# The last layer's attention: two buffers for key rows, one-hots placed elsewhere in the order, four tables of maxima

## The diff under test

In the sums, the key rows of each direction get two buffers with a semaphore each, and SyncE loads them three quads ahead, not two. VectorE's work of a quad is put in another order: the turned one-hots of the two directions, which stood together ahead of the quad's sums, and the arguments stand between pairs of sums. Plain one-hots are made three entries ahead, not two (AHEAD), and they lie in the memory of a table that is no longer used. In the maxima, four tables of maxima are raised by turns and joined at the end; the raises go by v, then k, after one wait for all eight reductions.

```diff
-AHEAD = 2
+AHEAD = 3
...
-                    for k in range(2):
-                        for v in range(QUAD):
-                            e = k * QUAD + v
+                    wait(dve, s_max, (q + 1) * 2 * QUAD)
+                    for v in range(QUAD):
+                        for k in range(2):
                             b = held[k][u * QUAD + v]
-                            wait(dve, s_max, q * 2 * QUAD + e + 1)
-                            wait(dve, s_top, q * 2 * QUAD + e)
+                            top, e = tops[2 * (v % 2) + k], k * QUAD + v
+                            wait(dve, s_top, q * 2 * QUAD + 2 * v + k - 3)
                             nc.vector.tensor_tensor(top[:, bass.ds(b, 1)], top[:, bass.ds(b, 1)], gm[:, w, e:e + 1], ALU.max).then_inc(s_top.sem, 1)
...
-        keys = [sb(f"keys{k}", [P, QUAD, SLOTS * P], BF16) for k in range(2)]
+        keys = [sb(f"keys{k}", [P, 2, QUAD, SLOTS * P], BF16) for k in range(2)]
...
-        oh = sb("oh", [P, RING, SLOTS, P])
+        if D.NG >= RING * P:
+            oh = K.ecA[:, 0:RING * P, :].rearrange("p (w n) r -> p w (n r)", w=RING).rearrange("p w (r v) -> p w r v", r=SLOTS)
+        else:
+            oh = sb("oh", [P, RING, SLOTS, P])
...
-                        wait(sp, s_ohT[k], q)
-                        sp.dma_start(keys[k][:, :, :].rearrange("p v e -> p (v e)"),
+                        wait(sp, s_ohT[k], q - 1)
+                        sp.dma_start(keys[k][:, u % 2, :, :].rearrange("p v e -> p (v e)"),
...
-                skewed(sp, n, [(1, load_rows), (2, load)])
+                skewed(sp, n, [(1, load_rows), (3, load)])
...
-                def turned(i, u):
-                    q = i * RING + u
-                    for k in range(2):
-                        wait(dve, s_key[k], (q + 1) * 16)
+                def turned(k):
+                    def run(i, u):
+                        q = i * RING + u
+                        wait(dve, s_key[k][u % 2], (i * (RING // 2) + u // 2 + 1) * 16)
                         wait(dve, s_l, q - 1)
...
-                def sums(i, u):
-                    q = i * RING + u
-                    for e in range(E):
-                        if e + AHEAD < E:
-                            onehots(q, e + AHEAD)
+                def sums(first, end):
+                    def run(i, u):
+                        q = i * RING + u
+                        for e in range(first, end):
+                            if e + AHEAD < E:
+                                onehots(q, e + AHEAD)
...
-                skewed(dve, n, [(2, turned), (1, arguments), (0, sums), (1, first_onehots)], blocks)
+                skewed(dve, n, [(0, sums(0, 2)), (1, arguments), (0, sums(2, 4)), (2, turned(0)), (0, sums(4, 6)), (2, turned(1)), (0, sums(6, E)),
+                                (1, first_onehots)], blocks)
...
-        top = sb("top", [P, NB], F32)
+            tops = l4.enter_context(nc.sbuf_tensor("tops", [P, 4, NB], F32))
...
-            vector_block(nc, counts, "top_start", [("v", lambda e: e.tensor_copy(top[:, :], sd[:, 0, :]))])
+            vector_block(nc, counts, "top_start", [("v", lambda e: e.tensor_copy(tops[:, :, :], bcast(sd[:, 0, :], 1, [P, 4, NB])))])
...
+                ("v", lambda e: e.tensor_tensor(tops[:, 0:2, :], tops[:, 0:2, :], tops[:, 2:4, :], ALU.max)),
+                ("v", lambda e: e.tensor_tensor(tops[:, 0, :], tops[:, 0, :], tops[:, 1, :], ALU.max)),
```

More of the change, by code:

```diff
@@ L1887, with attention_maxima @@
 QUAD = 4
-AHEAD = 2
+AHEAD = 3
 FAR = 2.0 ** 100
-def attention_maxima(nc, counts, D, K, name, XB, YB, score, top):
+def attention_maxima(nc, counts, D, K, name, XB, YB, score, tops):
     W = C + 2
@@ L2083, in attention_sums @@
         part = [ctx.enter_context(nc.psum_tensor(f"{name}_part{u}", [W, 1, P], F32)) for u in range(RING)]
-        s_key = [counts.get(f"expand_keys_loaded{k}0") for k in range(2)]
+        s_key = [[counts.get(f"expand_keys_loaded{k}{u}") for u in range(2)] for k in range(2)]
         s_in = [[counts.get(f"sum_rows_in{k}{u}", k == 0) for u in range(2)] for k in range(2)]
@@ L2097, in load @@
                         at = kr[0:1, 0:1]
-                        wait(sp, s_ohT[k], q)
-                        sp.dma_start(keys[k][:, :, :].rearrange("p v e -> p (v e)"),
-                                     bass.AP(tensor=at.tensor, offset=at.offset + q * (QUAD * SLOTS * P), ap=[[0, P], [1, QUAD * SLOTS * P]])).then_inc(s_key[k].sem, 16)
+                        wait(sp, s_ohT[k], q - 1)
+                        sp.dma_start(keys[k][:, u % 2, :, :].rearrange("p v e -> p (v e)"),
+                                     bass.AP(tensor=at.tensor, offset=at.offset + q * (QUAD * SLOTS * P), ap=[[0, P], [1, QUAD * SLOTS * P]])).then_inc(s_key[k][u % 2].sem, 16)
                 def load_rows(i, u):
@@ L2178, in _ @@
                 held = {}
-                def turned(i, u):
-                    q = i * RING + u
-                    for k in range(2):
-                        wait(dve, s_key[k], (q + 1) * 16)
+                def turned(k):
+                    def run(i, u):
+                        q = i * RING + u
+                        wait(dve, s_key[k][u % 2], (i * (RING // 2) + u // 2 + 1) * 16)
                         wait(dve, s_l, q - 1)
-                        nc.vector.tensor_scalar(ohT[k][:, u % 2, :, :].rearrange("p v e -> p (v e)"), keys[k][:, :, :].rearrange("p v e -> p (v e)"),
+                        nc.vector.tensor_scalar(ohT[k][:, u % 2, :, :].rearrange("p v e -> p (v e)"), keys[k][:, u % 2, :, :].rearrange("p v e -> p (v e)"),
                                                 K.iotac[:, :], None, ALU.is_equal).then_inc(s_ohT[k].sem, 1)
+                    return run
                 def arguments(i, u):
@@ L2206, in first_onehots @@
                         onehots(i * RING + u, e)
-                def sums(i, u):
-                    q = i * RING + u
-                    for e in range(E):
-                        if e + AHEAD < E:
-                            onehots(q, e + AHEAD)
[L2213 to L2217, removed]
+                def sums(first, end):
[4 more added lines that the diff above has]
+                                onehots(q, e + AHEAD)
+                            k, v = e // QUAD, e % QUAD
+                            wait(dve, s_mm, q * E + e + 1)
+                            wait(dve, s_acc, q * E + e)
+                            b = held[k][u * QUAD + v]
+                            nc.vector.tensor_tensor(accT[:, bass.ds(b, 1), :], accT[:, bass.ds(b, 1), :], part[e % RING][:, :, :], ALU.add).then_inc(s_acc.sem, 1)
+                    return run
                 def blocks(i):
@@ L2222, in blocks @@
                                                                            min_val=0, max_val=D.blocks - 1, skip_runtime_bounds_check_because=CLAMPED)[1]
-                skewed(dve, n, [(2, turned), (1, arguments), (0, sums), (1, first_onehots)], blocks)
+                skewed(dve, n, [(0, sums(0, 2)), (1, arguments), (0, sums(2, 4)), (2, turned(0)), (0, sums(4, 6)), (2, turned(1)), (0, sums(6, E)),
+                                (1, first_onehots)], blocks)
         NQs = D.NG // QUAD
         for k in range(2):
-            finished((s_key[k], 16 * NQs), *[(s, (QUAD if k == 0 else 1) * 8 * NQs) for s in s_in[k]], (s_ohT[k], NQs))
+            finished(*[(s, 8 * NQs) for s in s_key[k]], *[(s, (QUAD if k == 0 else 1) * 8 * NQs) for s in s_in[k]], (s_ohT[k], NQs))
         finished((s_acc, 2 * D.NG), *[(s, NQs) for s in (s_l, s_m, s_a, s_z)], *[(s, 2 * D.NG) for s in (s_oh, s_msg, s_mm)])
@@ L2569, in build @@
                 attention_rows(nc, counts, D, K, "ex3", t3, YB3, XB3, dn)
-            vector_block(nc, counts, "top_start", [("v", lambda e: e.tensor_copy(top[:, :], sd[:, 0, :]))])
-            attention_maxima(nc, counts, D, K, "mx3", XB3, YB3, score, top)
+            vector_block(nc, counts, "top_start", [("v", lambda e: e.tensor_copy(tops[:, :, :], bcast(sd[:, 0, :], 1, [P, 4, NB])))])
+            attention_maxima(nc, counts, D, K, "mx3", XB3, YB3, score, [tops[:, m, :] for m in range(4)])
             flat = score[:, :, :, :].rearrange("p k g r -> p (k g r)")
@@ L2575, in build @@
                 ("v", lambda e: e.scalar_tensor_tensor(flat, flat, 0.2, flat, ALU.mult, ALU.max)),
-                ("v", lambda e: e.tensor_tensor(node[:, 0, :], top[:, :], sd[:, 1, :], ALU.add)),
+                ("v", lambda e: e.tensor_tensor(tops[:, 0:2, :], tops[:, 0:2, :], tops[:, 2:4, :], ALU.max)),
+                ("v", lambda e: e.tensor_tensor(tops[:, 0, :], tops[:, 0, :], tops[:, 1, :], ALU.max)),
+                ("v", lambda e: e.tensor_tensor(node[:, 0, :], tops[:, 0, :], sd[:, 1, :], ALU.add)),
                 ("v", lambda e: e.scalar_tensor_tensor(node[:, 0, :], node[:, 0, :], 0.2, node[:, 0, :], ALU.mult, ALU.max)),
```

## The computation

```python
src = concatenate([src0, dst0, loop]); dst = concatenate([dst0, src0, loop])
xt = x @ W
logits = leaky_relu(s_node[src] + d_node[dst] + e_all, 0.2)
m = segment_max(logits, dst); z = exp(logits - m[dst])
denom = segment_sum(z, dst); att = z / denom[dst]
out = segment_sum(att[:, None] * xt[src], dst)
```

## Where the time went without the edit

| | us |
|---|---|
| median of 3 runs (range) | 18822.31 (18816.99 to 18825.23) |
| profiled execution, its time | 18811.49 |
| profiled execution, its span | 18809.8 |
| stretch of the maxima, 15360 to 16745 | 1385 |
| stretch of the sums, 16770 to 18705 | 1935 |
| PE busy in the whole span | 10981.5 (58%) |
| DVE busy in the whole span | 11371.1 (60%) |

### Profiler output for the unedited kernel

How to read it: one execution, slowest core, us unless ns; L and a number is a source line. 1 busy time by engine, 2 the same in 40 slices (tenths; PEclk the granted TensorE clock), 3 DMA queues, 4 the chain that set the end, 5 groups by cost and what they waited for, 6 DMA issues and landing times. The chain is left out here.

```text
span 18809.8 us, 330038 instructions
## 1 busy us (share of the span) xinstructions
PE 10981.5 (58%) x72558; PEld 8375.9 (45%) x72559; DVE 11371.1 (60%) x36489; ACT 4479.0 (24%) x11783; POOL 9133.8 (49%) x9907
## 2 busy tenths in 40 slices
PE   3565556565410777765876656645556754457765
PEld 3433333333210666654764434422236642236665
DVE  7977777777500344445557778842666557766666
ACT  0011111111100233320114310035001224445554
POOL 0067777777655577753624444400753443332222
PEclk8777787777755677765555655555556655568887
DMA  7522222222312333341219975557536876654444
GB/s 304 224 80 79 79 81 79 81 78 79 73 38 12 63 79 80 80 72 56 59 33 304 304 239 172 172 164 225 145 102 202 267 238 210 211 170 150 151 148 125
DMA packets 2091749, 2590.50 MB, mean 138 GB/s; under 512 B 839928, under 2 KB 1708737, under 8 KB 2091625
## 3 DMA queue, kind: packets, MB, share of 16 engines
q1 hardware_dynamic: 1737832, 1933.77, 34.0%
q0 software_dynamic: 353792, 655.45, 11.9%
HBM read 1738.72 MB, written 849.42 MB: 138 GB/s over the span
## 5 line engine op out<-in xcount | busy, mean ns | idle before, releaser
L549 POOL DMA_INDIRECT edges_by_dst<-rec,pos x1568 | 1572.5, 1003 | 1445.0 <-DVE rec L484 967.6
L976 POOL DMA_INDIRECT sc_rows<-src_table,sc_idx x1664 | 1594.0, 958 | 680.3 <-issue 494.4
L549 POOL DMA_INDIRECT edges_by_cell<-rec,pos x1568 | 1548.4, 987 | 511.8 <-issue 511.8
L1766 PE MATMUL gs_part<-gs_rows,gs_oh 128*128 128x192 bf16 x6528 | 1236.4, 359 | 800.2 <-DVE gs_oh L1739 545.7
L1680 PE MATMUL ex_rows<-table,ex_oh 128*128 x6528 | 1164.2, 347 | 900.2 <-DVE ex_oh L1648 421.3
L2163 PE MATMUL at_part<-at_oh,key_in_block 128*66 128x128 f32 x8704 | 1254.8, 314 | 563.7 <-DVE at_oh L2201 470.9
L1728 POOL DMA_INDIRECT gs_rows<-rows_by_src,chunk_read_by_src x1088 | 1122.2, 1031 | 861.5 <-PE gs_part L1766 701.5
L2163 PEld LDWEIGHTS at_part<-at_oh,key_in_block 128*66 128x66 f32 x8704 | 1187.6, 164 | 610.7 <-issue 587.2
L1680 PEld LDWEIGHTS ex_rows<-table,ex_oh 128*128 128x128 bf16 x6528 | 755.3, 132 | 1308.8 <-issue 1270.5
L1766 PEld LDWEIGHTS gs_part<-gs_rows,gs_oh 128*128 128x128 bf16 x6528 | 741.7, 131 | 1295.0 <-issue 696.1
L2135 ACT ACTIVATE key_in_block<-at_rows,first_node 128x66 f32<-128x66 f32 x4352 | 1107.0, 337 | 799.6 <-PE at_part L2163 786.5
(11 more groups left out here) (391 smaller groups left out, 26781.1 us busy)
## 6 DMA issues: line engine op xcount, KB each, us to landing
ex_keys<-src_key_rows SPq DMA_DIRECT2D x1632, 128.0 KB
rows_by_src<-ex_stage SPq DMA_DIRECT2D x1088, 192.0 KB
rowb<-sort_key_rows SPq DMA_DIRECT2D x392, 512.0 KB, 5.1
ex_keys<-dst_key_rows SPq DMA_DIRECT2D x1088, 128.0 KB
dst_rows_by_src<-patY SPq DMA_DIRECT2D x1, 104448.0 KB, 272.5
gs_rows<-dst_rows_by_src SPq DMA_DIRECT2D x544, 192.0 KB, 2.5
scored_dst_rows_by_src<-patZ SPq DMA_DIRECT2D x1, 71808.0 KB, 448.0
scored_rows_by_src<-ex_stage SPq DMA_DIRECT2D x544, 132.0 KB
```

Of the source, the lines that this page charges most:

```text
L549: nc.gpsimd.indirect_dma_start(out=out, out_offset=bass.IndirectOffsetOnAxis(ap=pos[:, u, k, j:j + 1], axis=0), in_=row, in_offset=None).t ...
L976: nc.gpsimd.indirect_dma_start(out=rows[:, u, j, :], out_offset=None, in_=tabS, in_offset=bass.IndirectOffsetOnAxis(ap=idx[:, u, j:j + 1], ...
L1766: m = nc.tensor.matmul(part[k][u][:, 0, :], oh[k][:, u % 2, r, :], rows[k][:, u, r, :], start=r == 0, stop=r == SLOTS - 1)
```

## Forecast, written ahead of the run

The prediction took a loop of waits, with no engine full, to bound the sums and VectorE the maxima. 18822 - 600 (sums) - 160 (maxima) = about 18060 us, between 17900 and 18320.

## Timing with the edit

New time over old: 0.9617, so faster.

| | before | after |
|---|---|---|
| median, us | 18819.65 (8 runs) | 18096.37 (8 runs, 18086.74 to 18102.09) |
| ratio, 95% interval | | 0.9617 [0.9606, 0.9627] |
| profiled span, us | 18809.8 | 18069.9 |
| maxima, first to last raise of the table, us | 1360.7 | 1202.2 |
| sums, first to last product, us | 1921.2 | 1349.9 |

The change takes 723 us off. Of the 740 us between the two spans, 158.5 lie in the maxima and 571.3 in the sums; the stages ahead differ by 8 us.

The account below looks back on a forecast made before the run.

Parts of the forecast that it names:

- 600 us gained in the sums: Attention sums, 136 quads: from 14.2 to 9.8 us a quad, 136 x 4.4 = about 600 us gained.
- 160 us in the maxima: Maxima: four tables by turns remove nearly all of 195 us of raises waiting for the one before; 160 us gained.
- Two key buffers and an earlier load would take away the key wait: Head of a quad in the sums: load issued a whole quad earlier, so VectorE's 269 us (2.3 a quad) should go.
- Spreading the turned one-hots and going three ahead would win most of VectorE's wait for products: Sums: TensorE goes on while VectorE makes turned one-hots, taking most of the 308 us (2.6 us a quad).
- VectorE's busy time, 8.8 us a quad, as the floor and 9.8 us as the size: Sums: once the waits go, VectorE's 8.8 us a quad is the floor; 9.8 us a quad was taken.
- Rows landing late under denser traffic and a cost of the relocated one-hots: Rival: late rows hold sums at 14.2 us a quad, relocated buffer loses the maxima's gain; 18870 us; slower 0.02.

## Review

### Why the prediction was right

The forecast was 18060 us, from 600 us gained in the sums and 160 us in the maxima; 18096 us was measured. Both terms held; one of the reasons did not, and part of the agreement is luck.

- **Main cause.** In the sums the old kernel issued the key loads late. SyncE's list put them behind a row load that waits for the previous quad's messages (1481 us of the 1700 sampled, while no key load waited for its buffer). The keys came 5 to 7 us after the issue, and VectorE stood 2.24 us a quad for them while TensorE went without plain one-hots. With nothing but those two loads exchanged in SyncE's list, on top of the new maxima, the kernel gained 640 us, where the maxima alone gain 161. So the exchange is worth 479 of the 562 us that the change gains beyond the maxima (723 less 161).
- **Two key buffers and an earlier load would take away the key wait: right, but not because of the second buffer.** Two buffers in the old order gained 639 us in all, the same as the exchange with one buffer. And with one buffer, the old place in SyncE's list and the spread order, the kernel gained 705 us at a ratio of 0.9625 [0.9609, 0.9641], which can't be told from the full change (0.9617 [0.9606, 0.9627]). There the turned one-hots stand later in the quad than the keys land. Each of the three hides the same delay, so their gains do not add.
- **Spreading the turned one-hots and going three ahead would win most of VectorE's wait for products, 2.6 us a quad: the step of the forecast that failed is this assignment.** Two key buffers with VectorE's old order took away the key wait alone, and brought the wait for products from 2.57 to 1.22 us a quad; all of the change together brought it to 0.65. So more than two thirds of that fall (1.35 of 1.92 us) were a consequence of late keys. Order and lead on top of two buffers are worth 0.9659 against 0.9617, about 80 us, and the third one-hot alone some 50 us of it. The forecast gave each of the two waits a remedy of its own. It came out near because both are idle time of one engine, which it counted once each, and both went: 4.16 us a quad, 566 us, where the sums got 571 us shorter.
- **How a wait of 2.24 us a quad (305 us over 136 quads) came to cost 479 us.** TensorE's wait for plain one-hots fell with it from 3.50 to 1.41 us a quad, and its mean granted clock in the sums rose from 0.84 to 0.96. VectorE waited less for products with it: 1.24 us a quad after the exchange where it was 2.57, 181 us over the stage, and 305 + 181 = 486 us is close to the 479 measured. Kept fed, TensorE spends more of the stage at the higher of its two levels, 2.4 GHz and not 1.2. The Trainium skill (TensorE: Matmul & The Clock Gate, "Part 1: The HAM clock gate") says that the array's clock is lowered after idleness and given back under load; the traces agree, with 0.84 where TensorE idled each quad and 0.92 to 0.96 in every kernel without the key wait. How much of the 174 us beyond the key wait is the clock and how much TensorE's shorter wait for one-hots was not separated. The clock is large enough to matter: TensorE's busy time in the stage fell from 1361 us for 13024 matmuls to 1134 us for 12848 after the exchange, from 104.5 to 88.2 ns each.
- **VectorE's busy time, 8.8 us a quad, as the floor and 9.8 us as the size: right in number, in part by luck.** In the profile the sums take 1349.9/136 = 9.9 us a quad. The starts of the arguments (L2199), one a quad, show what the 1.1 us above the floor is:

```profile
17064.68 0.19 DVE L2199 TENSOR_TENSOR first_node<-edge_scores,first_node 128x32 f32<-128x32 f32 x1 [0.16 <-DVE first_node L2196]
17073.50 0.19 DVE L2199 TENSOR_TENSOR first_node<-edge_scores,first_node 128x32 f32<-128x32 f32 x1 [0.16 <-DVE first_node L2196]
17082.33 0.19 DVE L2199 TENSOR_TENSOR first_node<-edge_scores,first_node 128x32 f32<-128x32 f32 x1 [0.17 <-DVE first_node L2196]
17090.82 0.69 DVE L2205 TENSOR_TENSOR cell_edge_term<-iota,dst_in_block 128x512 f32<-128x512 f32 x1 [1.65 <-issue]
17095.58 0.19 DVE L2199 TENSOR_TENSOR first_node<-edge_scores,first_node 128x32 f32<-128x32 f32 x1 [0.18 <-DVE first_node L2196]
17105.33 0.19 DVE L2199 TENSOR_TENSOR first_node<-edge_scores,first_node 128x32 f32<-128x32 f32 x1 [0.16 <-DVE first_node L2196]
```

  The same four quads as stretches, with each engine's busy time and the granted clock (PEclk):

```profile
core 0: us, PE busy (x) PEld busy (x) DVE busy (x) ACT busy (x) POOL busy (x), PEclk, DMA share, GB/s
17064.68:17073.50 8.82, 8.39 (x98) 7.95 (x97) 8.38 (x20) 7.99 (x34) 3.95 (x4) 1.00 0.78 268
17073.50:17082.33 8.83, 8.40 (x98) 8.00 (x97) 8.38 (x21) 8.03 (x34) 3.92 (x4) 1.00 0.71 246
17082.33:17095.58 13.25, 9.97 (x93) 9.57 (x92) 8.60 (x20) 8.08 (x34) 3.92 (x4) 0.79 0.52 180
17095.58:17105.33 9.75, 9.49 (x104) 9.33 (x104) 8.52 (x20) 8.33 (x34) 4.50 (x4) 0.93 0.54 178
```

  Inside the loop's body a quad takes 8.8 us, and VectorE, busy for 8.4 of them, waits there for no other engine (its one wait, 0.16 us, is for itself). TensorE is as busy there, at a granted clock of 1.00. At the turn of the loop, every fourth quad, a quad takes 12.4 to 13.2 us and the one after it 8.9 to 9.8; TensorE stands 3.0 us there, and its mean granted clock over these two quads is 0.79 and 0.93. These two quads are the 1.1 us. The forecast's 1.0 us above the floor was an allowance that stood on no row, and VectorE's busy time, 8.8 us a quad before, is 8.5 in the changed sums; that the numbers meet so closely is luck. With the loads exchanged and VectorE's old order a quad of the body takes 9.95 us, the one at the turn 12.0 and the one after it 10.0 to 11.3: the new order with its third one-hot makes the body shorter by 1.1 us a quad and gives some of that back at the turn, which leaves the 80 us named above.
- **160 us in the maxima: right in mechanism and size.** The maxima alone gained 161 us. Each raise no longer waits for the one before it: 195 us of that wait went, 29 us came back as the wait for the last reduction, and the stretch of the raises got 158.5 us shorter.
- **Rows landing late under denser traffic and a cost of the relocated one-hots, the way named for the other side, did not come.** With the new maxima and the relocated one-hots alone the sums took 1905 us, where they had taken 1921. Traffic in the sums rose from 149 to 212 GB/s, and ScalarE's wait for gathered rows is 4.7 us in the 1100 us sampled:

```profile
ACT key_in_block L2138 <- DMA at_rows<-scored_rows_by_src,chunk_read_by_src: 4.7, 9, 0.7
```

### What to carry to other kernels

When an engine waits for a transfer, look first at when it was issued and what stands ahead of it in the issuing engine's list: here an exchange of two list entries was worth as much as a second buffer. A wait at the head of a stage shows up again as its neighbours' waits, so two waits in one loop may need one remedy and not two; take away the first and see what is left of the other. Remedies for one delay are alternatives: each of the three here took 478 to 544 of the sums' 562 us by itself (the order together with the third one-hot).

### What the runs showed of the hardware

- **A transfer's row shows its issue, not its wait or its landing.** A key load is a row of 0.33 us, yet in the kernel before the instructions that waited for the two loads of a quad began 5.0 and 6.8 us after the start of those rows. SyncE's wait for messages ahead of its loads lies outside their rows too: only the view of waits has it, with 1481 us of 1700. The Trainium skill says so too (Perfetto Trace Analysis, "DMA Instruction — HWDGE (DVE, Sync)"): neither the wait for semaphores nor the movement of the data lies in the window that the profile reports. The trace agrees, with 0.33 us against 5.0 and 6.8.
- **A chain of small dependent VectorE operations pays a step between each two.** Eight raises of 128 x 1 began 0.36 us apart while each waited for the one before; with four tables, where each waits for the fourth before, all eight took 1.25 us together:

```profile
16003.49 0.16 DVE L2050 TENSOR_TENSOR top<-top,mx_gm 128x1 f32 x1 [0.20 <-DVE top L2050]
16003.85 0.16 DVE L2050 TENSOR_TENSOR top<-top,mx_gm 128x1 f32 x1 [0.20 <-DVE top L2050]
```

```profile
16002.67 1.25 DVE L2050 TENSOR_TENSOR tops<-tops,mx_gm 128x1 f32 x8 [0.23 <-DVE mx_gm L2041]
```

  (The first fence is the timeline of the kernel before, the second that of the changed one.)
- **The turn of a loop is dear.** In the changed sums VectorE idles 1.65 us there and TensorE 3.0 us (46.1/28 and 84.0/28), and the quad takes 3.6 to 4.4 us longer (12.4 to 13.2 against 8.8). Part of this came with the new order: with VectorE's old order and the loads exchanged the quad at the turn is only 2.0 us longer than those of the body (12.0 against 9.95). The new trip's block numbers are loaded into registers of both engines at that place; that the load is the cause was not tried.
